# Attention with heads of 8 in a two-layer decoder: value products in four column groups, and sums as products with ones

## The chip, the cores and the metric

The kernel runs on one core of one Trainium2 chip, in a single launch. The core has TensorE (PE, with its weight loads listed as PEld), VectorE (DVE), ScalarE (ACT), GpSimd (POOL) and SyncE (SP), a shared SBUF of 128 partitions and the accumulators of TensorE, PSUM, in 8 banks of 128 x 512 float32. The metric is the time of one execution on the device in microseconds, lower is better; the time given is the median of three runs.

## The reference, cut to what matters

Two sequences of 256 tokens with 128 features (512 rows, kept as 4 tiles of 128 x 128) go through two decoder layers. Each layer is self-attention, cross-attention and a mixture of experts, and each of these is followed by a residual sum and a layer norm:

```
layer 0: A0  self-attention, 16 heads of 8, causal, position slopes, low-rank additions to the weights
         X0  cross-attention to a context of 2 x 512 rows, 16 heads of 64, one null key
         E0  8 experts of 256, the 2 best of each token
layer 1: A1  self-attention, 16 heads of 8, window of 64 keys and the 64 before
         X1  cross-attention, 16 heads of 8, causal with a padding mask (keys: 2 x 256 rows)
         E1  64 experts of 88, the 6 best of each token, at most 64 tokens each, and a shared expert
per head:  p = exp(s - max s);  o = (p @ v) / sum(p);   y = concat(o) @ Wo;   x = norm(x + y)
```

The change touches the three attentions with heads of 8 (A0, A1, X1), the loads at the start, and the last norm.

## The kernel before, in words

The five engine programs are written out by hand as five functions of one block, and every dependence between engines is a semaphore that one side raises and the other waits for. Nothing reorders the instructions: each engine takes them in the order of its program.

**Units.** An attention with heads of 8 is done in units of two heads, `g` = 0 to 47: 8 units for each sequence `j` = `g // 8`, two sequences for each of A0, A1, X1. A pipeline over steps `t` moves them: at step `t` TensorE computes the scores of unit `t` (A0 and X1: of two units at every second step, `score_two`, L668; A1: `score_a1`, L649), VectorE takes minima (`lows`, L1603 and L1592) and in A0 and X1 adds the mask, at step `t+1` ScalarE takes exponentials (`exps`, L1287), at step `t+2` TensorE turns them (`flip`, L680, two banks, 4 and 5) and ScalarE copies both turned tiles to SBUF (`flip_out`, L1297), and at step `t+3` TensorE multiplies them with the values (`attend`, L703) into bank 6. The scores of the two units of a round go to banks 0 to 3, so the next `score_two` waits until VectorE has read them (`att.neg`). Three rings of buffers hold the exponentials and the turned tiles.

**Value products and sums.** `v` is kept in `VM` (A0, A1) or `VX` (X1), 36 columns wide for each group of four heads: 32 of values (8 of them this head's, the rest zeros), and 4 that hold a single column of ones, which makes the sum of the head's exponentials. The output of one head pair goes to partitions 0 to 35 and 64 to 99 of bank 6, so two matmuls stand in two halves of the array's columns. A float32 matmul is two instructions (passes), each with its own weight load; a transpose is one.

**After 8 units** ScalarE copies bank 6 to SBUF (`heads_out`, L1309), TensorE turns it (`sums`, L726), VectorE takes reciprocals of the 32 sums of a row and spreads them over 256 columns (`inverted`, L1626, L1629), TensorE turns these back (`spread`, L733), VectorE multiplies (`divided`, L1636), TensorE multiplies with the output weights, padded with zero rows (`out_proj`, L744), VectorE adds the residual (`resid`, L1644) and norms. These steps are hung into the pipeline at fixed steps: `sums` at t = 11, `spread` at 12, `out_proj` at 13, and so on. Bank 6 is free for the next 8 units when `heads_out` is done.

**Around them.** In A0's last steps (t = 14 to 18) TensorE also makes the first keys, values and queries of X0 (L803, L809, L797), with a ScalarE copy after each. The start loads everything over SP's queue in a fixed order (L470 to L494), only the context over ScalarE's (L1272); TensorE waits for the constants before it turns `X` (L630), and the null-key weights of X0 (`null_weights`, L779, L782) wait for a VectorE step that stands behind the wait for seven small loads (`SMALL`). At the end VectorE adds the rows of 16 fetched experts (`blend`, L2085, 24 of them), then the scattered ones from bank 6 (L2105), and norms 4 tiles in one go (L1569 to L1581), with the root on GpSimd (L541).

## Time and profile before

| | us |
|---|---|
| median of 3 runs (434.95 to 438.36) | 437.83 |
| the profiled execution | 436.9 |
| its span, first to last instruction | 434.0 |
| TensorE busy | 397.1 (92%) |
| VectorE busy | 266.6 (61%) |
| ScalarE busy | 253.3 (58%) |
| GpSimd busy | 137.5 (32%) |

The stages follow one another: start to 11.6 us, A0 to 69.6, X0 to about 209, E0 to 254.9, A1 to 294.5, X1 to 337.8, E1 to the end. Matmuls are pipelined: a row of several matmuls lasts from the first start to the modelled end of the last, and the next row may start before that end, so the distance between two starts says what a group costs, not its length. The shares of busy time are means over stages with different limits.

### The profile page before, as it was taken

The numbers are of one execution on the slowest core, as the hardware profiler recorded it, in microseconds if no ns is written. First come the engines' busy times: TensorE is split into PE (matmuls) and PEld (weight loads), VectorE is DVE, ScalarE is ACT, GpSimd is POOL, SyncE is SP. The second block draws the span as 40 slices with busy tenths as digits, with TensorE's granted clock in tenths as the row PEclk, the third lists the DMA queues.
The fourth block names the chain that finished last, engine by engine and source line by source line (L and its number), as shares of the span: only waits on it lengthen the run. The fifth ranks groups of instructions, "written<-read, shape, count | busy, mean of one in ns | idle before, by whom it ended". The sixth has DMA issues, their size and how long they took to land.

```text
span 434.0 us, 9468 instructions
## 1 busy us (share of the span) xinstructions
PE 397.1 (92%) x3366; PEld 281.1 (65%) x3366; DVE 266.6 (61%) x944; ACT 253.3 (58%) x657; POOL 137.5 (32%) x183
## 2 busy tenths in 40 slices
PE   4798998999999999989998989998999989999993
PEld 3565665555666666556797967675566545878992
DVE  1458654786466444887647564556676695655666
ACT  1279975577557654567415357777998245454440
POOL 5000011948587883563013010010100000007770
PEclk9779999999999999999999999999999999999997
DMA  8940000100010022000030000000000000675531
GB/s 269 332 179 2 2 1 20 36 20 21 19 35 20 20 57 88 0 2 0 2 101 0 2 2 2 2 4 2 2 0 2 2 0 2 183 219 166 151 124 30
DMA packets 18321, 23.01 MB, mean 53 GB/s; under 512 B 2691, under 2 KB 16731, under 8 KB 18019
## 3 DMA queue, kind: packets, MB, share of 16 engines
q1 hardware_dynamic: 14291, 19.26, 14.3%
q10 hardware_dynamic: 3216, 1.57, 1.2%
q0 software_dynamic: 768, 1.57, 1.2%
q8 instruction: 27, 0.44, 0.4%
q14 instruction: 19, 0.16, 0.1%
HBM read 21.02 MB, written 1.38 MB: 52 GB/s over the span
## 4 chain that ended last, share of the span: by engine, by line
PE 67%; DVE 12%; ACT 9%; POOL 5%; issue 4%; DMA 1%; POOLq 0%; SPq 0%; DVEq 0%; ACTq 0%
PE ps L848 5%; PE ps L836 5%; PE ps L1233 5%; PE ps L821 5%; PE ps L680 4%; POOL region L571 4%; PE ps L987 3%; PE ps L703 3%; PE ps L1250 3%; PE ps L1205 3%; ACT region L1287 3%; DVE region L1603 3%; PE ps L976 3%; PE ps L1243 3%; PE ps L668 2%
## 5 line engine op out<-in xcount | busy, mean ns | idle before, releaser
L571 POOL TENSOR_SCALAR region<-region,XI 128x512 f32<-128x512 f32 x48 | 76.0, 1595 | 36.8 <-DVE XI L1722 36.7
L541 POOL TENSOR_TENSOR rstd<-ve,mhalf 128x2 f32<-128x2 f32 (+1 forms) x17 | 13.0, 767 | 183.8 <-DVE ve L1576 183.8
L1712 DVE CUSTOM_DVE_ANT_0 region<-ps,negpad,SN 128x512 f32<-128x512 f32 x64 | 46.2, 747 | 20.6 <-PE ps L821 20.5
L1287 ACT ACTIVATE region<-region,NM 128x128 f32<-128x128 f32 (+1 forms) x128 | 47.8, 451 | 7.3 <-DVE NM L1611 4.7
L1362 ACT ACTIVATE region<-region,XM 128x513 f32<-128x513 f32 x64 | 45.7, 719 | 0.7 <-DVE XM L1712 0.7
L1297 ACT COPY region<-ps 128x384 f32<-128x384 f32 (+1 forms) x96 | 38.0, 452 | 9.5 <-PE ps L680 9.5
L617 POOL DMA_INDIRECT VM<-expert_rows,row_i x24 | 25.3, 1052 | 52.6 <-DMA expert_rows<-region 45.6
L680 PE MATMUL ps<-cs,region 128*128 128x128 f32 x256 | 39.4, 288 | 1.8 <-ACT region L1297 1.6
L836 PEld LDWEIGHTS ps<-cs,region 128*128 128x128 f32 x256 | 28.6, 141 | 17.0 <-POOL region L571 7.9
L836 PE MATMUL ps<-cs,region 128*128 128x128 f32 x256 | 33.8, 275 | 3.8 <-POOL region L571 1.9
L680 PEld LDWEIGHTS ps<-cs,region 128*128 128x128 f32 x256 | 28.4, 144 | 13.0 <-issue 7.6
L821 PE MATMUL ps<-region 64*128 64x512 f32 x128 | 31.8, 615 | 0.0
L848 PE MATMUL ps<-region 128*64 128x256 f32 x256 | 31.2, 385 | 0.0
L1603 DVE CUSTOM_DVE_ANT_0 region<-ps,cs 128x128 f32<-128x128 f32 x64 | 19.1, 353 | 11.6 <-PE ps L668 11.5
L1734 DVE COPY region<-ps 128x512 f32<-128x512 f32 x32 | 22.0, 687 | 5.6 <-PE ps L836 5.5
L2074 DVE TENSOR_TENSOR HG<-GG,ps 88x128 f32<-88x128 f32 x32 | 9.1, 283 | 26.1 <-PE ps L1233 13.7
L1603 DVE CUSTOM_DVE_ANT_0 region<-ps,negrel 128x128 f32<-128x128 f32 x64 | 19.0, 353 | 9.8 <-PE ps L668 9.6
L1352 ACT ACTIVATE region<-ps 128x256 f32<-128x256 f32 x16 | 6.1, 384 | 30.9 <-PE ps L797 30.9
L703 PE MATMUL ps<-region,VM 128*36 128x64 f32 (+2 forms) x384 | 23.9, 259 | 0.0
L1374 ACT COPY region<-ps 128x512 f32<-128x512 f32 x32 | 18.5, 578 | 9.1 <-PE ps L836 9.1
L848 PEld LDWEIGHTS ps<-region 128*64 128x64 f32 x256 | 17.0, 136 | 9.6 <-issue 2.5
L1287 ACT ACTIVATE region<-ps,NM 128x128 f32<-128x128 f32 x64 | 18.7, 396 | 6.1 <-DVE NM L1592 6.1
(255 smaller groups left out, 811.0 us busy)
## 6 DMA issues: line engine op xcount, KB each, us to landing
x0ring<-in_w_x SPq DMA_DIRECT2D x16, 192.0 KB
w13r<-in_w_e SPq DMA_DIRECT2D x16, 176.0 KB
OC<-in_w_e SPq DMA_DIRECT2D x16, 176.0 KB
e0w<-in_w_e SPq DMA_DIRECT2D x1, 2048.0 KB
w2r<-in_w_e SPq DMA_DIRECT2D x16, 88.0 KB
wo_all<-in_w_e SPq DMA_DIRECT2D x16, 88.0 KB
hs<-in_halfs SPq DMA_DIRECT2D x1, 1024.0 KB
C<-in_ctx ACTq DMA_DIRECT2D x1, 512.0 KB, 4.1
```

The source lines that it names most:

```text
L571: last = nc.gpsimd.tensor_scalar(SR[:, v % HR, q, 0:S2], SR[:, v % HR, q, 0:S2], XI[:, v % HR, q:q + 1], None, ALU.mult)
L617: nc.gpsimd.indirect_dma_start(FETCH[:, j, :], None, expert_rows[:, :], bass.IndirectOffsetOnAxis(row_i[:, j:j + 1], 0)).then_inc(e1.fetch ...
L680: last = nc.tensor.transpose(ps[:, PT_BANK + k, j * P:(j + 1) * P], SRA[:, g % RING_A, k, j * P:(j + 1) * P], ident)
L703: last = nc.tensor.matmul(ps[64 * k:64 * k + VW, O_BANK, pair * T + span.start:pair * T + span.stop], v[:, 2 * pair + k, :], PTA[:, g % RI ...
L821: nc.tensor.matmul(ps[:, S_BANK + 2 * k + q, :], QC[rows, u % 2, q * P:(q + 1) * P], KC[rows, u % 2, :], start=True, stop=True).then_inc(x ...
L836: last = nc.tensor.transpose(ps[:, T_BANK + half, (kt % 2) * T + q * P:(kt % 2) * T + (q + 1) * P], SR[:, v % HR, q, kt * P:(kt + 1) * P], ...
L848: last = nc.tensor.matmul(ps[XD * k:XD * k + XD, XO_BANK, (u % 2) * T:(u % 2 + 1) * T], VC[:, u % 3, kt, k * XD:(k + 1) * XD], TR[(2 * u + ...
L1287: last = nc.scalar.activation(probs, ps[:, 2 * (g % 2) + k, cols] if stage == A1 else probs, ACT.Exp, bias=NM[:, g % RING_A, 2 * k + q:2 * ...
L1297: nc.scalar.copy(PTA[:, g % RING_A, k, 0:w], ps[:, PT_BANK + k, 0:w]).then_inc(att.flip_act, 1)
L1362: last = nc.scalar.activation(SR[:, v % HR, q, :], SR[:, v % HR, q, :], ACT.Exp, bias=XM[:, v % HR, q:q + 1], scale=-1.0, accum_out=XS[:, ...
L1603: last = nc.vector.tensor_tensor_reduce(out=SRA[:, slot, k, cols], in0=ps[:, bank + k, cols], in1=terms[:, cols], scale=1.0, scalar=3e38, ...
L1712: last = nc.vector.tensor_tensor_reduce(out=SR[:, v % HR, q, 0:S2], in0=ps[:, 2 * k + q, :], in1=negpad[:, b, :], scale=1.0, scalar=SN[:, ...
```

## The change

- **Value products** (`attend_two`): two units at every second step, at `t+4` instead of `t+3`. The 4 heads go to the 4 column groups of 32 of bank 6 (`VW` = 32), columns 0 to 255; the sums come from the same number of matmuls again, with a tile of ones (`ones`) instead of the values, into columns 256 to 511 of the same bank. So every sum stands 8 times, once beside each output feature.
- **Division**: `heads_out`, `sums`, `inverted` and `spread` are gone. `divided` is a reciprocal of 128 x 256 out of PSUM and one product of 128 x 256. `out_proj` has 2 matmuls in place of 4. What followed comes two steps earlier. Bank 6 is now free when `divided` is done.
- **Turned tiles**: in A0 and X1 VectorE copies the second tile of every odd unit (`by_dve`), ScalarE the other three of four.
- **Start**: the identity is loaded by itself and before `X`; A0's weights go over ScalarE's queue, the context over SP's; the null key's two loads come 5th and 6th and have a semaphore of their own. TensorE runs 14, 12 and 6 products of zeros around the first steps. The VectorE step for the null-key weights stands before the first `lows`.
- **End**: the last norm is done in two halves, the first after 21 of 24 blends.

The core of the diff:

```diff
+        def by_dve(g):
+            return stage_of(g) != A1 and g % 2 == 1
@@ sync
             sp.dma_start(lora_sb[:], lora).then_inc(ld.lora, 16)
+            sp.dma_start(cs[:, C_ID:C_KM], consts[:, C_ID:C_KM]).then_inc(ld.ident, 16)
             sp.dma_start(X[:], x.rearrange("(t p) d -> p t d", p=P)).then_inc(ld.x, 16)
-            sp.dma_start(cs[:, 0:C_NH], consts[:, 0:C_NH]).then_inc(ld.consts, 16)
-            sp.dma_start(wa0[:], w_a0).then_inc(ld.w_a0, 16)
+            sp.dma_start(cs[:, C_KM:C_NH], consts[:, C_KM:C_NH]).then_inc(ld.consts, 16)
+            sp.dma_start(nkv[:], null_kv).then_inc(ld.null, 16)
+            sp.dma_start(cs[:, C_NH:], consts[:, C_NH:]).then_inc(ld.null, 16)
...
@@ tensor
-            def attend(g):
+            def attend_two(g):
...
-                pe.wait_ge(att.flip_act, 2 * g + 2)
-                for c in range(T // W if stage == A1 else 2):
-                    for k in range(2):
...
-                        last = nc.tensor.matmul(
-                            ps[64 * k:64 * k + VW, O_BANK, pair * T + span.start:pair * T + span.stop],
-                            v[:, 2 * pair + k, :], PTA[:, g % RING_A, k, probs],
-                            start=False, stop=False, skip_group_check=True)
-                last.then_inc(att.heads, 1)
+                pe.wait_ge(att.flip_act, act_flips(g + 2))
+                if by_dve(g + 1):
+                    pe.wait_ge(att.flip_dve, dve_flips(g + 2))
+                for first in (0, T):
+                    for c in range(T // W if stage == A1 else 2):
+                        for i in range(4):
...
+                            last = nc.tensor.matmul(
+                                ps[32 * i:32 * i + 32, O_BANK, first + span.start:first + span.stop],
+                                ones[:, int(stage == A1 and c == 0), r, :] if first else v[:, i, :],
+                                PTA[:, (g + i // 2) % RING_A, i % 2, probs],
+                                start=False, stop=False, skip_group_check=True)
+                last.then_inc(att.heads, 2)
...
-                    if step_units(steps, t - 3) is not None:
-                        attend(steps[t - 3])
+                    g = step_units(steps, t - 4)
+                    if g is not None and g % 2 == 0:
+                        attend_two(g)
...
+            pe.wait_ge(const_ready, 1)
+            zeros_early(14)
             pe.wait_ge(ld.lora, 16)
...
+            zeros_early(12)
             pe.wait_ge(ld.x, 16)
+            pe.wait_ge(ld.ident, 16)
+            turn(X)
+            zeros_early(6)
             pe.wait_ge(ld.consts, 16)
-            turn(X)
@@ scalar
-                for k in range(2):
+                for k in range(1 if by_dve(g) else 2):
                     act.wait_ge(att.flipped, 2 * g + k + 1)
@@ vector
+            def flip_out(g):
+                if g >= RING_A:
+                    dve.wait_ge(att.heads, g - RING_A + 1)
+                dve.wait_ge(att.flipped, 2 * g + 2)
+                nc.vector.tensor_copy(PTA[:, g % RING_A, 1, :], ps[:, PT_BANK + 1, 0:BLK]).then_inc(att.flip_dve, 1)
...
             def divided(j):
-                dve.wait_ge(att.spread, j + 1)
-                nc.vector.tensor_tensor(OT[:], OS[:].rearrange("p s q -> p (s q)"), ps[:, Y_BANK, :],
-                                        ALU.mult).then_inc(att.divided, 1)
+                dve.wait_ge(att.heads, PAIRS_A * (j + 1))
+                nc.vector.reciprocal(RZ[:], ps[:, O_BANK, T:2 * T]).then_inc(att.inverse, 1)
+                dve.wait_ge(att.inverse, j + 1)
+                nc.vector.tensor_tensor(OT[:], RZ[:], ps[:, O_BANK, 0:T], ALU.mult).then_inc(att.divided, 1)
...
-            for j in range(3 * K1, NT * K1):
+            for j in range(3 * K1, 3 * K1 + 3):
+                blend(j)
+            dve.wait_ge(e1.added, PAIRS - FETCHED)
+            scattered_too(0)
+            norm_stats(nm.LAST_0, half(R, 0), EPS_POST)
+            for j in range(3 * K1 + 3, NT * K1):
                 blend(j)
             dve.wait_ge(e1.blended, NT * K1)
...
+            scattered_too(1)
+            norm_stats(nm.LAST_1, half(R, 1), EPS_POST)
+            norm_apply(nm.LAST_0, half(R, 0), half(X, 0))
+            norm_apply(nm.LAST_1, half(R, 1), half(X, 1))
```

How this moves the instructions, in three places. **TensorE in A0, from the flips before the last of the first sequence's value products to the out-projection** (L680/L689 turn the exponentials, L703/L715 are the value products, L726 `sums`, L668/L675 scores, L733 `spread`, L744/L743 `out_proj`). Before:

```order
L703 MATMUL ps<-region,VM 36x128 x2
L726 MATMUL ps<-cs,region 128x128 x4
L668 MATMUL ps<-region2,QT 128x128 x4
L668 MATMUL ps<-region2,QT 128x256 x4
L680 MATMUL ps<-cs,region 128x128 x6
L703 MATMUL ps<-region,VM 36x256 x2
L703 MATMUL ps<-region,VM 36x128 x2
L733 MATMUL ps<-cs,region 128x128 x4
L680 MATMUL ps<-cs,region 128x128 x6
L703 MATMUL ps<-region,VM 36x256 x2
L703 MATMUL ps<-region,VM 36x128 x2
L744 MATMUL ps<-wout,OT 128x128 x4
```

and with the change:

```order
L689 MATMUL ps<-cs,region 128x128 x6
L715 MATMUL ps<-region,VM 32x256 x4
L715 MATMUL ps<-region,VM 32x128 x4
L715 MATMUL ps<-region,ones 32x256 x4
L715 MATMUL ps<-region,ones 32x128 x4
L689 MATMUL ps<-cs,region 128x128 x6
L743 MATMUL ps<-wout,OT 128x128 x2
L675 MATMUL ps<-region2,QT 128x128 x4
L675 MATMUL ps<-region2,QT 128x256 x4
```

The two turns are gone, and the out-projection stands one flip behind the last value products and ahead of the next scores, so what it waits for holds up these scores.

**VectorE at the same place** (the ISA rows are the masked minima of one unit and the reads of an accumulator). Before, `inverted` behind the `lows` of a unit:

```order
L1603 ISA region,MN<-ps,cs 128x256
L1603 ISA MN 128x1
L1611 TENSOR_TENSOR NM<-MN,cs 128x4
L1626 RECIPROCAL RZ<-ps 128x32
L1629 COPY region<-RZ 128x8x32 x2
L1603 ISA region,MN<-ps,cs 128x128
L1603 ISA MN 128x1
```

and with the change:

```order
L1580 TENSOR_TENSOR NM<-MN,cs 128x4
L1603 RECIPROCAL RZ<-ps 128x256
L1605 TENSOR_TENSOR OT<-RZ,ps 128x256
L1572 ISA region,MN<-ps,cs 128x128
L1572 ISA MN 128x1
L1572 ISA region,MN<-ps,cs 128x256
L1572 ISA MN 128x1
L1572 ISA region,MN<-ps,cs 128x128
L1572 ISA MN 128x1
L1572 ISA region,MN<-ps,cs 128x256
L1572 ISA MN 128x1
L1580 TENSOR_TENSOR NM<-MN,cs 128x4
```

The long reciprocal and the product stand one unit earlier than `inverted` did, between the `lows` of the two units of a round.

**VectorE at the end.** Before:

```order
L2085 SCALAR_TENSOR_TENSOR R<-VM,w_k,R 128x128 x5
L2105 TENSOR_TENSOR R<-ps,R 128x512
L1569 BN_STATS st<-R 128x6 x4
L1573 BN_AGGR mv<-st 128x2 x4
L1576 TENSOR_SCALAR ve<-mv 128x4
L1581 TENSOR_SCALAR X<-R,mv,rstd 128x128 x4
```

and with the change:

```order
L2047 SCALAR_TENSOR_TENSOR R<-VM,w_k,R 128x128 x2
L2064 TENSOR_TENSOR R<-ps,R 128x256
L1542 BN_STATS st<-R 128x6 x2
L1546 BN_AGGR mv<-st 128x2 x2
L1549 TENSOR_SCALAR ve<-mv 128x2
L2047 SCALAR_TENSOR_TENSOR R<-VM,w_k,R 128x128 x3
L2064 TENSOR_TENSOR R<-ps,R 128x256
L1542 BN_STATS st<-R 128x6 x2
L1546 BN_AGGR mv<-st 128x2 x2
L1549 TENSOR_SCALAR ve<-mv 128x2
L1554 TENSOR_SCALAR X<-R,mv,rstd 128x128 x4
```

Three blends now stand behind the first read of the scattered sum in bank 6.

## Rows read from the trace of the kernel before

**Rows 1.** Windows: A0, A1, X1; stretch: length, busy time and instructions by engine, clock.

```profile
22.19:69.64 47.45, 43.71 (x395) 28.65 (x394) 28.94 (x167) 39.83 (x106) 2.96 (x7) 0.95 0.10 41
254.87:294.54 39.67, 36.33 (x597) 26.77 (x597) 20.24 (x46) 29.17 (x103) 2.87 (x4) 1.00 0.01 2
294.54:337.90 43.36, 39.51 (x409) 25.89 (x409) 28.56 (x168) 37.24 (x101) 2.15 (x3) 1.00 0.01 2
```

**Rows 2.** Chain of waits, start: start us, us, what.

```profile
1.64 5.14 DMA cs<-in_consts
...
13.26 2.58 issue
15.84 2.91 PE ps L779 x16
18.75 3.51 PE ps L782 x16
```

**Rows 3.** Windows of one microsecond, start: the last number but two is the clock.

```profile
17.00:18.00 1.00, 1.00 (x7) 0.70 (x5) 0.96 (x7) 0.00 (x0) 0.00 (x0) 0.50 1.05 392
27.00:28.00 1.00, 1.00 (x10) 0.57 (x10) 0.57 (x5) 1.00 (x4) 0.00 (x0) 1.00 0.00 0
```

**Rows 4.** Timeline, A0 with the clock up: start us, us, engine, line, what.

```profile
49.56 0.94 PE L668 MATMUL ps<-region,QT 32*128 32x128 f32 x16
...
50.43 0.87 PE L680 MATMUL ps<-cs,region 128*128 128x128 f32 x6
...
51.23 0.85 PE L703 MATMUL ps<-region,VM 128*36 128x256 f32 x8
...
52.01 0.65 PE L733 MATMUL ps<-cs,region 128*128 128x128 f32 x4
...
55.12 0.94 PE L668 MATMUL ps<-region,QT 32*128 32x128 f32 x16
```

**Rows 5.** Timeline, end of A0: last exponentials, first scores of X0.

```profile
60.91 1.49 ACT L1287 ACTIVATE region<-region,NM 128x128 f32<-128x128 f32 x4 [0.15 <-DVE NM L1611]
...
69.64 1.99 PE L821 MATMUL ps<-region 64*128 64x512 f32 x8
```

**Rows 6.** Groups of instructions by shape: count, busy us, mean ns, idle before.

```profile
L1722 DVE RECIPROCAL XI<-XS 128x2 f32<-128x2 f32 x32 | 5.3, 165 | 20.4 <-ACT region L1362 20.4
L1626 DVE RECIPROCAL RZ<-ps 128x32 f32<-128x32 f32 x6 | 2.1, 357 | 12.0 <-PE ps L726 12.0
L1807 DVE RECIPROCAL GS<-EZ 128x16 f32<-128x16 f32 x2 | 0.5, 253 | 0.1
L1644 DVE TENSOR_TENSOR R<-ps,XB 128x256 f32<-128x256 f32 x4 | 1.7, 424 | 2.9 <-PE ps L744 2.7 <-DVE T L1952 0.2
L1297 ACT COPY region<-ps 128x384 f32<-128x384 f32 x64 | 27.3, 478 | 4.5 <-PE ps L680 4.5
```

**Rows 7.** The page's groups: the masked minima of A0, four a unit.

```profile
L1603 DVE CUSTOM_DVE_ANT_0 region<-ps,cs 128x128 f32<-128x128 f32 x64 | 19.1, 353 | 11.6 <-PE ps L668 11.5
```

**Rows 8.** Timeline, A1: value products of one unit, and the next scores.

```profile
273.32 0.64 PE L703 MATMUL ps<-region,VM 128*36 128x64 f32 x16
273.90 0.67 PE L649 MATMUL ps<-region,QT 32*64 32x128 f32 x16
```

**Rows 9.** Weight loads: the group of L703 (A0, A1), and the timeline in A1.

```profile
L703 PEld LDWEIGHTS ps<-region,VM 128*36 128x36 f32 x384 | 14.0, 112 | 9.4 <-issue 6.3
...
273.32 0.48 PEld L703 LDWEIGHTS ps<-region,VM 128*36 128x36 f32 x16 [0.17 <-issue]
```

**Rows 10.** Timeline, the end.

```profile
424.79 2.05 PE L1250 MATMUL ps<-YS,e0w 128*128 128x128 f32 x16
...
425.24 1.90 DVE L2085 SCALAR_TENSOR_TENSOR R<-VM,w_k,R 128x128 f32<-128x128 f32 x5
...
429.54 1.04 POOL L541 TENSOR_TENSOR rstd<-ve,mhalf 128x4 f32<-128x4 f32 x1 [6.46 <-DVE ve L1576]
430.62 1.11 DVE L1581 TENSOR_SCALAR X<-R,mv,rstd 128x128 f32<-128x128 f32 x4 [1.23 <-POOL rstd L541]
```

More of the change, by code:

```diff
@@ L292, in decoder @@
             w_a0 = sem("load_w_a0")
+            ident = sem("load_ident")
+            null = sem("load_null")
             ctx = sem("load_ctx")
@@ L333, in decoder, with norm_slots @@
             (CN0, CN1, A0_0, PRE_0, A0_1, PRE_1, OUT_0, POST_0, OUT_1, POST_1, E0_0, E0_1, A1_0, A1_1, X1_0, X1_1,
-             LAST) = range(17)
-        NORM_TILES = (4, 4) + 14 * (2,) + (4,)
+             LAST_0, LAST_1) = range(18)
+        NORM_TILES = (4, 4) + 16 * (2,)
+        def norm_slots(n):
+            first = 2 if n == nm.LAST_1 else 0
+            return range(first, first + NORM_TILES[n])
         def normed(n, tiles=None):
@@ L403, in place_of, with dve_flips, act_flips @@
             return seq_of(g) % B, g % 2, g % PAIRS_A // 2
+        def by_dve(g):
+            return stage_of(g) != A1 and g % 2 == 1
+        def dve_flips(g):
+            return sum(by_dve(i) for i in range(g))
+        def act_flips(g):
+            return 2 * g - dve_flips(g)
         def step_units(steps, t):
@@ L513, in _ @@
             for half in range(2):
-                sp.wait_ge(ln_done, normed(nm.LAST, 2 * half + 2))
+                sp.wait_ge(ln_done, normed(nm.LAST_1 if half else nm.LAST_0))
                 sp.dma_start(tiles_out[:, 2 * half:2 * half + 2], X[:, 2 * half:2 * half + 2]).then_inc(stored, 16)
@@ L594, in _ @@
             pool.wait_ge(x0.heads, UNITS)
-            nc.gpsimd.memset(region[:, 5632:5632 + 2304], 0.0).then_inc(vm_zero, 1)
-            pool.wait_ge(vm_zero, 3)
-            for b in range(B):
-                for r in range(4):
-                    last = nc.gpsimd.memset(VX[:, b, r, :, :, 32 + r:33 + r], 1.0)
-            last.then_inc(const_ready, 1)
+            nc.gpsimd.memset(region[:, 5632:5632 + 8 * 8 * VW], 0.0).then_inc(const_ready, 1)
             root(nm.E0_0)
@@ L619, in _ @@
                                                  ).then_inc(e1.fetched[tile], 16)
-            root(nm.LAST)
+            root(nm.LAST_0)
+            root(nm.LAST_1)
         @block.tensor
@@ L742, in out_proj, with zeros_early @@
                 for t in range(2):
-                    for pair in range(2):
-                        last = nc.tensor.matmul(ps[:, Y_BANK, t * P:(t + 1) * P],
-                                                OT[:, pair * T + t * P:pair * T + (t + 1) * P], wout[:, j // B, pair, :],
-                                                start=(pair == 0), stop=(pair == 1))
+                    last = nc.tensor.matmul(ps[:, Y_BANK, t * P:(t + 1) * P], OT[:, t * P:(t + 1) * P], wout[:, j // B, :],
+                                            start=True, stop=True)
                 last.then_inc(att.y, 1)
+            def zeros_early(n):
+                for _ in range(n):
+                    nc.tensor.matmul(ps[:, 1, 0:P], zh[:], zh[:], start=True, stop=True)
+            pe.wait_ge(const_ready, 1)
+            zeros_early(14)
             pe.wait_ge(ld.lora, 16)
@@ L1751, in _ @@
                 x0_lows(2 * u)
-                if u == 0:
-                    divided(1)
                 if u >= 1:
@@ L1973, in _ @@
             gate_peak(0)
-            inverted(5)
+            divided(5)
             two_parts(0)
-            divided(5)
             gate_scores(0)
@@ L2119, in t @@
         return a(name).T
-    def by_pairs(w):
-        rows = np.zeros((2, 2, 64, P), np.float32)
-        rows[:, :, 0:32] = w.reshape(2, 2, 32, P)
-        return rows.reshape(2, P, P).transpose(1, 0, 2)
     consts, halfs = shape_constants()
```

246 lines of the change are left out of this document (91 added, 155 removed).

## The prediction

> **What bounds the kernel now.** I read the windows of the stages first. TensorE is busy 43.7 of 47.4 us in A0, 36.3 of 39.7 in A1 and 39.5 of 43.4 in X1; ScalarE follows in A0 and X1 with 39.8 and 37.2, VectorE has 28.9 and 28.6 [rows 1]. So A1 is TensorE's alone, while A0 and X1 are a ring of three engines of which none is full: there a saving on one engine counts only where the others don't wait for something else. X0, E0 and the experts of E1 aren't touched. Second, the chain of waits at the start: the constants land at 6.78 us, the scores are then done at 13.26, and TensorE idles 2.58 us until the small loads let VectorE make the null-key operands; the null-key weights take 2.91 and 3.51 us [rows 2]. Third, the clock: in these microseconds it is granted at 0.50 (1.2 of 2.4 GHz), and at 27 us it is 1.00 [rows 3]. Fourth, single groups by the distance of their starts, the places where a sequence ends, and the tail.
>
> **Start.** Four savings, by the clock and the gap. (1) `X`, the identity and the weights now stand behind 0.28 MB less than the first turn waited for, since the context goes last: about 1.2 us. (2) The idle 2.58 us go: the null-key loads have their own semaphore, and the VectorE step is ahead of the first `lows`; its 0.5 us hide under the first scores. (3) The zeros fill TensorE's waits at the start, and from the null-key weights on I take the full clock: 6.42 us become 3.2 [rows 2, 3]. (4) The next scores and two flips, 0.87 and 2 x 0.80 at full clock [rows 4], stood at half of it: -2.5. Sum -9.5; I take **-9.0**, as VectorE (two units of minima, 1.3 us each, a norm application of 1.1 between) then sets this round. Bounds: -3.8 if the clock comes as late as before ((1) and (2) only), -11 if it is up before the projections. The loads that are now later (context, masks) are needed by VectorE and ScalarE some microseconds after they land.
>
> **Value products, A0 and X1.** A pass of 128 columns costs 0.107 us by itself (6 transposes last 0.87, 4 last 0.65: 0.11 each [rows 4]). The 8 passes of a unit hold 1,536 columns, 1.28 us one after the other, and take 0.78 (52.01 - 51.23): two at a time, 0.64, and 0.14 around them. Two units now have 32 passes, 6,144 columns, 5.12 us: four at a time 1.28 + 0.14 = 1.42, two at a time 2.70; before 2 x 0.78 = 1.56. No row shows four streams of 128 rows at once; the scores show four of 32 rows (16 passes, 3,072 columns, 2.56 us alone, in 50.43 - 49.56 = 0.87 [rows 4]), that is four at a time with 0.23 around. I take 1.42, a saving of 0.14 a pair that I count at nothing in A0, and keep 2.70 as a bound.
>
> **Division.** Removed for each sequence: ScalarE's copy of 512 columns, about 0.6 after the 0.478 of 384; two turns on TensorE, 0.65 each by the row and 0.58 with their overlap [rows 4]; VectorE's 0.36 and two copies, about 0.5; half of the out-projection's 8 passes (0.65 + 4 x 0.11 = 1.1, to 0.55). Added: a reciprocal of 256 columns. Reciprocals of 2, 16 and 32 columns take 165, 253 and 357 ns [rows 6]: 6.3 and 6.5 ns a column, so 0.165 + 254 x 0.0063 = 1.77 us. Bounds: 0.42, what a sum of this shape takes, and 2.86, 8 times the 357 ns. I take 1.77, since three rows lie on one line; with the product (0.42, as that sum) `divided` is 2.2 us. The Trainium skill ("VectorE: DVE Perf Modes", "The DVE is not a fixed-function vector unit") says that reciprocal is an iterative divide with a repeat count of 8; at its 0.96 GHz an estimate from that is 8.3 ns a column, and the sum would be 0.4 us worse at each of six places. The rows' 6.3 ns decide.
>
> What waits for it: the out-projection, which stands ahead of the next scores on TensorE, and the second unit of the round on VectorE. Round at a sequence's end in A0: scores 0.87, flip 0.80, `attend_two` 1.42, `divided` 2.2, `lows` of the second unit 1.3 (four minima of 353 ns, a little overlapped [rows 7]), signals 0.1: 6.7 us; before 55.12 - 49.56 = 5.56 [rows 4]. With the next round's residual and norm: **+1.5**.
>
> **Copies by VectorE.** 8 copies each in A0 and X1 leave ScalarE (478 ns [rows 6]) and cost VectorE about 0.45. They stand right behind the second `lows` of a round, while TensorE does the next scores (0.87), so they hide; ScalarE's 3.8 us are worth something only where it is last.
>
> **End of A0.** Keys, values and queries of X0 come two steps earlier, out of the drain. Before, the last exponentials end at 62.40 and the scores of X0 start at 69.64: 7.2 us [rows 5]. Now: a query and null copy 0.5, flip 0.8, one copy of 0.48 (the other beside it), `attend_two` 1.42, signals and a query projection 0.8: 4.0, so -3.2. The norms no longer stand between the last two rounds' minima: the last exponentials come 2 us earlier. `divided` (2.2) stands ahead of X0's first minima on VectorE, where before 0.86 stood, and 0.69 of the product is gone behind them: +0.6. Together **-4.6** (bounds -7, -1).
>
> **A1.** The value products of a unit cost 273.90 - 273.32 = 0.58 us [rows 8]: 16 passes of 64 columns, 0.85 us alone, 0.43 two at a time, and 0.14. A pair now has 64 passes, 3.41 us alone, 0.85 four at a time: 1.0 at best. But a pass is a load and a matmul, and the 16 loads of a unit stand (480 - 112) / 15 = 25 ns apart, one lasting 112 ns [rows 9]. 64 x 25 ns + 0.14 = **1.75**, in place of 1.16. The high bound is 64 times the whole 0.58 / 16 = 36 ns: 2.3. I take the middle one, a spacing really seen. Eight pairs: +4.7. At the sequence's end -1.7 (two turns, half an out-projection) and +1.1 for the wait for `divided`, which nothing hides on TensorE. **+4.1** (bounds -2, +8.5). The Trainium skill speaks against this part: "TensorEngine Tiling (Array Packing)", "Performance Considerations", warns not to take the tiling factor from a dimension that's already small, a matmul of one column having the latency of one of 60. By its 60 cycles, an estimate of 25 ns at 2.4 GHz, the sum is the one taken; no faster spacing is shown by a row.
>
> **X1.** Pairs -0.14 each, two sequence ends with -1.7 of TensorE's work each, against the wait: at the passage from A1 the second unit's minima stand behind `attend_two` (1.75) and `divided`, which I work out as 2.6 us later for the next round, and as +1.2 at the middle sequence end, as in A0. Rounds between, ScalarE's and TensorE's, gain 0.3 to 1. Net **-0.5** (bounds -4, +3). Before the gate `divided` is 0.65 us longer than the three pieces it replaces, of which the missing turns hide half: **+0.3**.
>
> **Tail.** The last scatter ends at 426.84 [rows 10]. Before, VectorE's blends run beside it and 4.9 us later the norm's application ends (431.73). Sum and statistics of four tiles take 429.54 - 427.14 = 2.4, half of it about 1.4, since the small instructions don't halve. Now three blends (0.38 each, 1.90 / 5) stand behind the wait for the scatter: 1.4, blends 1.1, 1.4 again, root about 0.8 of 1.04, half the application 0.6, signals 0.4: 5.7. **+0.8**.
>
> **Sum.** -9.0 + 1.5 - 4.6 + 4.1 - 0.5 + 0.3 + 0.8 = -7.4 on the profiled execution's 436.9: 429.5. The median of the runs is 0.9 higher than that execution: **430.4**.
>
> **Rivals.**
> - *Only two column groups stream at once* (15%). For: no row shows more with 128 rows. Against: the four row groups of the scores. 1.28 us more on each of 16 pairs in A0 and X1, 20.5 us; TensorE's idle time there is 3.7 + 3.9 us, so about 13 come onto the path: 443.5, slower than before. It decides from about 0.5 us more a pair, where the gain is used up.
> - *The clock comes no earlier* (15%): products of zeros don't count as work, or the gaps between them are enough. For: the half clock held through 10 us of matmuls [rows 2, 3]. -3.8 in place of -9.0: 435.6.
> - *A1 pays 36 ns a pass* (10%): 8 x 0.55 more: 434.8.
> - *More comes out* (13%): in A1 the passes run at 1.0 us a pair, -6; or X1 follows its relieved engines, -4. About 422. For the first the Trainium skill ("TensorEngine Tiling (Array Packing)", "Key Properties") says that different tiles can load and multiply in parallel; no run here shows it at this size.
> - My forecast, 425 to 434 by itself: 47%.
>
> About 1% (4.4 us) is what a measurement of this kernel can tell from no change. Faster by more, under 433.5: the forecast and the fourth rival, 60%. Within: the second and third, 25%. Slower: the first, 15%. The range leaves out most of the first rival: 422 to 440.
>
> **What would show it.** In the profile after: null-key weights in about 3.2 us with the clock at 1.00 by then; value products of a pair 1.4 us in A0, 1.75 in A1; a reciprocal of 1.8 us with TensorE idle 1 us ahead of the out-projection; scores of X0 at about 57 us; A1 4 us longer, X1 the same; from the last scatter to the end 0.8 more. Wrong if a pair in A0 costs 2.7, or if the half clock lasts to 20 us.

## The result, and the profile after

| | before | changed |
|---|---|---|
| median of 20 runs each, us | 436.35 (434.95 to 438.42) | 434.29 (428.96 to 437.27) |
| profiled execution, its span, mean clock | 436.9, 434.0, 0.983 | 434.73, 432.9, 0.977 |

The ratio is 0.994 (95% interval 0.9918 to 0.9961): faster by 0.6%, some 2 us, where 7.4 less was forecast. The ratio compares fast runs only, since some executions of either kernel (5 of these 20 of the changed one) are a per cent or so longer, so it can differ a little from the quotient of the medians. In a second measurement, beside the experiments below, it was 433.72 and 0.9939 (0.991 to 0.9969).

The timelines of both kernels give each part by the distance between the starts of the same scores. The parts add up to the difference of the spans.

| part | forecast | measured |
|---|---|---|
| start to the third scores (28.89; 20.52) | -9.0 | -8.4 |
| from there to A0's last scores (55.12; 51.45) | +1.5 | +4.7 |
| from there to X0's third scores (83.36; 77.60) | -4.6 | -2.1 |
| A1 (254.87 to 294.54; 249.12 to 290.95) | +4.1 | +2.2 |
| X1 (294.54 to 337.90; 290.95 to 336.12) | -0.5 | +1.8 |
| up to the last gated product (423.43; 421.77) | +0.3 | +0.1 |
| tail | +0.8 | +0.6 |
| sum | -7.4 | -1.1 |

The windows of the changed kernel, with the columns of [rows 1]: A0, A1 and X1 as there, and three stretches inside them.

```profile
20.52:63.34 42.82, 36.30 (x473) 24.93 (x473) 29.38 (x151) 31.16 (x83) 2.41 (x3) 0.96 0.18 72
249.12:290.95 41.83, 35.75 (x793) 26.87 (x793) 21.02 (x44) 28.36 (x101) 2.87 (x4) 0.92 0.01 3
290.95:336.12 45.17, 37.17 (x561) 25.71 (x560) 33.95 (x172) 33.62 (x93) 2.15 (x3) 0.96 0.01 2
44.00:47.00 3.00, 3.00 (x27) 1.79 (x29) 2.86 (x18) 2.29 (x7) 0.70 (x1) 0.50 0.01 3
277.00:282.00 5.00, 5.00 (x89) 3.82 (x88) 2.52 (x9) 2.93 (x10) 1.44 (x2) 0.50 0.01 3
297.00:300.00 3.00, 3.00 (x22) 1.96 (x22) 2.55 (x15) 1.97 (x5) 0.71 (x1) 0.51 0.00 0
```

TensorE has less to do in A1 and X1 than in [rows 1] (35.75 against 36.33, 37.17 against 39.51), and both stages are longer: it stands idle 6.1 and 8.0 us in place of 3.3 and 3.9, and three stretches run at the lower level of its clock (0.50, 1.2 GHz), where before A1 and X1 show 1.00 throughout, and A0 from 28 us on. Each follows an idle time at a sequence's end. The first, in A0, on TensorE:

```profile
38.69 0.62 PE L715 MATMUL ps<-region,ones 128*32 128x256 f32 x12
39.24 0.88 PE L689 MATMUL ps<-cs,region 128*128 128x128 f32 x6
41.69 0.68 PE L743 MATMUL ps<-wout,OT 128*128 128x128 f32 x4 [1.57 <-issue]
42.85 0.94 PE L675 MATMUL ps<-region,QT 32*128 32x128 f32 x16 [0.47 <-DVE MN L1572]
43.72 1.35 PE L689 MATMUL ps<-cs,region 128*128 128x128 f32 x6
44.85 0.63 PE L701 MATMUL ps<-hs,zh 128*128 128x512 f16 x1
45.42 1.51 PE L715 MATMUL ps<-region,VM 128*32 128x256 f32 x16
46.70 1.16 PE L715 MATMUL ps<-region,ones 128*32 128x256 f32 x16
47.79 1.12 PE L810 MATMUL ps<-CNT,x0ring 128*128 128x512 f32 x2
...
50.36 1.16 PE L816 MATMUL ps<-x0ring,CNT 128*128 128x128 f32 x8 [0.78 <-ACT region L1337]
51.45 0.94 PE L675 MATMUL ps<-region,QT 32*128 32x128 f32 x16
```

And VectorE's timeline beside it:

```profile
39.38 1.76 DVE L1603 RECIPROCAL RZ<-ps 128x256 f32<-128x256 f32 x1 [0.79 <-PE ps L715]
41.17 0.42 DVE L1605 TENSOR_TENSOR OT<-RZ,ps 128x256 f32<-128x256 f32 x1
41.51 0.28 DVE L1572 CUSTOM_DVE_ANT_0 region<-ps,cs 128x128 f32<-128x128 f32 x1
...
42.73 0.16 DVE L1580 TENSOR_TENSOR NM<-MN,cs 128x4 f32<-128x4 f32 x1
```

The out-projection waits for the division, and the next scores for minima that stand behind it: together 2.04 us idle. The round with this wait in it, from the scores at 36.13 to those at 42.85, lasts 6.72 us, as forecast (6.7). What was not forecast is the next one. There six turns take 1.35 us (0.88 at full clock), the first products of a pair 1.51 (0.86). With the keys and values of X0 (L810, L816) the round from 42.85 to 51.45 lasts 8.60 us; its counterpart in [rows 4] took 5.56. In A1, on TensorE, the same:

```profile
271.47 0.65 PE L715 MATMUL ps<-region,VM 128*32 128x64 f32 x32
271.94 0.63 PE L715 MATMUL ps<-region,ones 128*32 128x64 f32 x32
272.50 0.67 PE L656 MATMUL ps<-region,QT 32*64 32x128 f32 x16
...
276.65 1.20 PE L743 MATMUL ps<-wout,OT 128*128 128x128 f32 x4 [2.90 <-DVE OT L1605]
...
280.31 1.08 PE L715 MATMUL ps<-region,VM 128*32 128x64 f32 x32
```

The 64 passes of a pair cost 272.50 - 271.47 = 1.03 us, where two units of [rows 8] cost 1.16; it is the end of the sequence that is dear. Behind the wait the four passes of the out-projection take 1.20 us (0.68 at full clock) and the scores 1.13 (0.67). VectorE there first has X1's keys, then the division:

```profile
272.37 1.91 DVE L1627 TENSOR_SCALAR region<-ps,vec,cs 128x256 f32<-128x256 f32 x4 [0.63 <-ACT region L1304]
274.19 1.75 DVE L1603 RECIPROCAL RZ<-ps 128x256 f32<-128x256 f32 x1
275.98 0.42 DVE L1605 TENSOR_TENSOR OT<-RZ,ps 128x256 f32<-128x256 f32 x1
```

The end, on VectorE, which answers to [rows 10]:

```profile
425.22 0.42 DVE L2064 TENSOR_TENSOR R<-ps,R 128x256 f32<-128x256 f32 x1 [0.90 <-PE ps L1235]
...
426.56 1.12 DVE L2047 SCALAR_TENSOR_TENSOR R<-VM,w_k,R 128x128 f32<-128x128 f32 x3
...
430.03 0.60 DVE L1554 TENSOR_SCALAR X<-R,mv,rstd 128x128 f32<-128x128 f32 x2 [0.38 <-POOL rstd L552]
```

### The profile page after: what moved, and what is told of

Its sections match the earlier page's. It is cut to its first block, busy times and chain, and to the rows that moved or that the text cites. A ratio compares the mean times of both kernels' runs of the same rounds, so it can differ in the third digit from the quotient of the medians.

```text
span 432.9 us, 10414 instructions
## 1 busy us (share of the span) xinstructions
PE 389.4 (90%) x3838; PEld 279.8 (65%) x3838; DVE 278.5 (64%) x950; ACT 244.3 (56%) x635; POOL 137.0 (32%) x176
## 4 chain that ended last, share of the span: by engine, by line
PE 66%; DVE 15%; ACT 7%; POOL 5%; issue 3%; DMA 2%; SPq 1%; POOLq 0%; DVEq 0%; ACTq 0%
PE ps L855 5%; PE ps L843 5%; PE ps L1218 5%; PE ps L715 5%; PE ps L689 5%; PE ps L828 4%; POOL region L582 4%; PE ps L1235 4%; PE ps L987 3%; DVE region L1572 3%; PE ps L1190 3%; PE ps L976 3%; PE ps L816 3%; PE ps L675 3%; PE ps L1228 3%
## 5 line engine op out<-in xcount | busy, mean ns | idle before, releaser
L689 PE MATMUL ps<-cs,region 128*128 128x128 f32 x256 | 40.9, 295 | 1.4 <-ACT region L1282 1.2
L1282 ACT COPY region<-ps 128x384 f32<-128x384 f32 (+1 forms) x80 | 32.1, 441 | 14.6 <-PE ps L689 14.2
L843 PEld LDWEIGHTS ps<-cs,region 128*128 128x128 f32 x256 | 28.6, 141 | 17.0 <-POOL region L582 7.9
L689 PEld LDWEIGHTS ps<-cs,region 128*128 128x128 f32 x256 | 29.4, 147 | 12.9 <-issue 9.1
L843 PE MATMUL ps<-cs,region 128*128 128x128 f32 x256 | 33.8, 275 | 3.8 <-POOL region L582 1.9
L816 PEld LDWEIGHTS ps<-x0ring,CNT 128*128 128x128 f32 x128 | 15.5, 191 | 7.6 <-issue 5.0
```

Of the source, the lines that this page charges most:

```text
L689: last = nc.tensor.transpose(ps[:, PT_BANK + k, j * P:(j + 1) * P], SRA[:, g % RING_A, k, j * P:(j + 1) * P], ident)
L816: last = nc.tensor.matmul(ps[:, bank, t * P:(t + 1) * P], CNT[:, b * S2 + t * P:b * S2 + (t + 1) * P], x0ring[:, u % WRING, 2, :], start=T ...
L843: last = nc.tensor.transpose(ps[:, T_BANK + half, (kt % 2) * T + q * P:(kt % 2) * T + (q + 1) * P], SR[:, v % HR, q, kt * P:(kt + 1) * P], ...
L1282: nc.scalar.copy(PTA[:, g % RING_A, k, 0:w], ps[:, PT_BANK + k, 0:w]).then_inc(att.flip_act, 1)
```

## Experiments

All are edits of the changed kernel, unless another is named; "before" in a ratio is the kernel before on the same chip. The runs come from five chips, on which the kernel before has medians of 436.1 to 437.4 us; a difference of about 1 us between two times from different chips is not clear of noise.

### The products of values, group by group

```diff
-                for first in (0, T):
-                    for c in range(T // W if stage == A1 else 2):
-                        for i in range(4):
+                for i in range(4):
+                    for first in (0, T):
+                        for c in range(T // W if stage == A1 else 2):
```

> The value products of a pair are issued group by group in place of turn by turn: all passes of one column group, then the next. Same passes, same results. Theory A, passes stream together only where neighbours in the queue lie in different column groups: then a pair of A0 takes about 5 us in place of 1.44 and of A1 3.5 in place of 1.03, some 60 us more in all, 490 to 500. Rival B, a pass costs its weight load and the floor of a matmul whatever its neighbour: A1 stays at 1.0 to 1.2 a pair, and the total within 5 us of 434.

475.9 us in one run. A pair of A1 goes from 270.09 to 273.20, 3.11 us in place of 1.03, a pair of A0 from 22.06 to 25.52, 3.46 in place of 1.44. Theory A in kind, two thirds of it in size: passes stream beside each other where neighbours in the queue use different column groups.

### The clock behind the wait

```diff
             def out_proj(j):
+                for _ in range({0: 7, 2: 13, 3: 12}.get(j, 0)):
+                    nc.tensor.matmul(ps[:, Y_BANK, :], zh[:], hs[:, G_ONE:G_ONE + 512], start=True, stop=True)
                 pe.wait_ge(att.divided, j + 1)
```

> Ahead of the wait for the division, products with zeros (0.22 us each at full clock, 7, 13 and 12 of them) fill the idle TensorE at the ends of the first sequence of A0 and of both of A1; nothing else changes. Theory A, the half clock behind the wait is a cost of its own: 1.9 us in A0 (a round of score, flips and value products 1.9 us longer than the same work elsewhere), about 3 behind the first wait of A1 and 1 behind the second come back, with the clock at 1.00 in 43:48, 276:283 and 296:300; 434.3 - 5 = 429. Rival B, the wait alone costs, and what stands behind it has slack for the slower clock: the waits stay as long as they are, 433.5 to 435.

432.20 us, ratio 0.992 (0.9892 to 0.9948). The waits end when they did, and the two stretches are now at full clock:

```profile
42.00:48.00 6.00, 5.22 (x65) 3.26 (x66) 5.73 (x33) 4.71 (x12) 1.39 (x2) 1.00 0.01 4
...
272.00:284.00 12.00, 11.61 (x234) 7.88 (x232) 6.89 (x15) 7.57 (x27) 1.44 (x2) 1.00 0.01 3
```

The first stretch holds the round of A0 behind the wait, the second the end of A1's first sequence; in the changed kernel both have 0.50 in them. The round of A0 falls from 8.60 to 6.98 us (41.89 to 48.87). At the third place theory A missed: the zeros keep the clock at 1.00 to 296 us, but behind the next idle time (0.87 us) it is at 0.51 and 0.50 from 297 to 300. It fell also at 316 to 321 and 338 to 341 us, where the changed kernel's profile kept it, so the medians show 1.5 of the 5.

One profile doesn't show that the zeros did it: in the run with the loads in the old order (below), which has no zeros in this wait, the clock stays at 1.00 too and the A0 round takes the same 6.98 us. The runs do show it. The granted clock has a median of 0.988 over this kernel's 12 runs and of 0.976 over the changed kernel's 20. So a half clock behind the wait is a cost of its own, 1.6 us in A0's round; how much of it an execution pays depends on where the clock falls.

### The division left out

```diff
-                nc.vector.reciprocal(RZ[:], ps[:, O_BANK, T:2 * T]).then_inc(att.inverse, 1)
+                nc.vector.tensor_copy(RZ[:], ps[:, O_BANK, T:2 * T]).then_inc(att.inverse, 1)
```

> The reciprocal of 128x256 (1.76 us) is replaced by a plain copy of the same tile (0.42 by the product's row): the division is left out, its waits and everything else stay. It prices the division at all six sequence ends. Theory A, six times 1.34 us lie on the path and the idle stretches, then 1 us, no longer cost the clock: -8 and -5, with the clock at 1.00 through A1: 421 to 424. Rival B, only the wait: -8 at most, 426 to 428, with the half clock still there. Rival C, off the path: 433 to 434.

424.51 us, 0.977 (0.9723 to 0.9818). 9.2 less than the changed kernel, between theory A and rival B; rival C is refuted. Six times 1.34 are 8.0, but the time can't all be put down to them: the median clock rose from 0.976 to 0.984 with it. So most of the reciprocals lie on the path; whether all six do isn't separated from the clock. In the profile the clock still fell (means of 0.55 to 0.64 at 249 to 253, 275 to 277 and 291 to 295 us), so only a part of theory A's second half came.

### X0's projections back in the drain

```diff
-                if t == 12:
+                if t == 14:
                     pe.wait_ge(att.resid, 1)
                     project_k(0, Y_BANK)
```

and so the four steps after it, and ScalarE's copies of their results.

> In A0, the key, value and query projections for X0 and the turn between them go two steps later, on TensorE and ScalarE, to where they stood before the change: in the drain behind the last scores. Nothing else changes. Theory A, work moved out of the drain is paid for where it lands (the round from 42.85 lasts 8.6 us, with 2.3 us of these projections in it): that round shortens by 1.5 to 2.3, the drain from 51.45 to the scores of X0 grows by 3 to 4, net +1 to +2, so the move was worth 1 to 2 and not the 3.2 of the prediction: 435.5 to 436.5. Rival B, the move hid all of its 3.2 us and the long round is the clock's and the division's: +3.2, 437.5.

433.68 us (0.9937, 0.991 to 0.9965) beside 433.72: no difference. On TensorE:

```profile
41.68 0.94 PE L675 MATMUL ps<-region,QT 32*128 32x128 f32 x16 [0.47 <-DVE MN L1572]
47.70 0.94 PE L675 MATMUL ps<-region,QT 32*128 32x128 f32 x16 [0.20 <-DVE MN L1572]
...
62.10 1.13 PE L828 MATMUL ps<-region 64*128 64x512 f32 x4 [0.47 <-ACT region L1333]
```

The round takes 6.0 in place of 8.6, the drain 14.4 in place of 11.9. What the move takes out of the drain it puts into a round that has no room for it; neither theory had it at nothing.

### The yardstick

> The changed kernel itself, on the same chip as the other three of this group: the yardstick for them. 433 to 435.

433.72 us, 0.9939. Its profile has third scores at 19.42 and X0's first at 62.15, and keeps the full clock behind a 2.90 us wait at 275 us, but not in A0 nor at 290 us. Here are this wait and the window of A1:

```profile
275.36 0.68 PE L743 MATMUL ps<-wout,OT 128*128 128x128 f32 x4 [2.90 <-DVE OT L1605]
...
247.84:286.84 39.00, 32.94 (x792) 24.74 (x793) 21.03 (x44) 28.29 (x101) 2.86 (x4) 1.00 0.01 4
```

So the same kernel with the same wait takes 39.00 us for A1 at full clock, and 41.83 where the clock falls behind it: the half clock is worth 2.8 us there.

### VectorE's copies

```diff
         def by_dve(g):
-            return stage_of(g) != A1 and g % 2 == 1
+            return False
```

> ScalarE copies all four turned tiles of a pair in A0 and X1, as before the change; VectorE none. Theory A, ScalarE sets the steady rounds of A0 and X1 (two exponentials 3.0 us and four copies 1.7 to 1.9 in a round of 3.9), so eight rounds of each stage's sixteen grow by 0.5 to 0.9: +8 to +12, 443 to 446. Rival B, VectorE's copies are what lengthens the rounds at sequence ends, which then shorten by 1 each: +4, 438. Rival C, TensorE sets the rounds: no change.

434.56 us (0.9985, 0.9946 to 1.0023), 0.8 over the yardstick by the medians and 2.0 by the ratios, whose intervals overlap: nearest to rival C. X1's rounds last 3.9 us in both, which is TensorE's own work; ScalarE is full (12.00 of the 12 us from 302 us) and no later.

### The start

Three kernels: the loads in the old order; no products with zeros; both.

```diff
             sp.dma_start(lora_sb[:], lora).then_inc(ld.lora, 16)
-            sp.dma_start(cs[:, C_ID:C_KM], consts[:, C_ID:C_KM]).then_inc(ld.ident, 16)
             sp.dma_start(X[:], x.rearrange("(t p) d -> p t d", p=P)).then_inc(ld.x, 16)
+            sp.dma_start(cs[:, C_ID:C_KM], consts[:, C_ID:C_KM]).then_inc(ld.ident, 16)
...
-            zeros_early(14)
...
-            zeros_early(12)
```

> The loads go back to the order and the queues of the kernel before (X ahead of the identity, the query-key-value weights fourth on SyncE's queue, the null key's data and weights later, the context on ScalarE's); the products with zeros and all else stay as changed. Theory A, most of the start's 8.4 us is the order of the loads: third scores at 26 to 28 us, 438 to 440. Rival B, it is the clock: they start at 22 to 23, and the whole at 435 to 437.

> The 32 early products with zeros are left out; the loads' order and all else stay as changed. Theory A, the clock of the start is theirs: the half clock lasts past 16 us as in the kernel before, third scores at 24 to 26 us, 438 to 440. Rival B, the earlier loads alone give TensorE work soon enough: within 1 us of the changed kernel, 433 to 435.

> Both parts of the start undone at once: the loads' old order and queues and no products with zeros; all else as changed. Each alone kept third scores at 19.9 and 20.6 us. Theory A, either of them is enough for a full clock by 20 us, and without both the half clock lasts as in the kernel before: third scores at 26 to 28.5 us, the whole 4 to 8 over the changed kernel, 438 to 442. Rival B, neither matters and the 8 us come from something else that moved (the null key's weights, which no longer wait for all small loads): 434 to 435.

434.45, 435.07 and 436.06 us (ratios 0.9959, 0.9969, 0.9986); third scores at 19.91, 20.58 and 21.52 us. TensorE with both undone:

```profile
12.54 2.54 PE L783 MATMUL ps<-wo_all,region 128*16 128x128 f32 x16
15.01 1.95 PE L786 MATMUL ps<-nk,region 128*128 128x2 f32 x16
16.88 0.94 PE L675 MATMUL ps<-region,QT 32*128 32x128 f32 x16
```

Loads and zeros are worth 1 to 2 us of the 8.4: all three theories A missed, and the times lie near their rivals' or 1 us outside them. The null key's weights start with no idle time ahead of them, and by the lengths of the rows the clock comes up within the first of them, without a zero: 2.54 and 1.95 us, where [rows 2] have 2.91 and 3.51, and then scores of 0.94 where the kernel before took 1.67. (I go by lengths, since the granted clock reads 1.00 from the first instruction on, over scores at 10.94 us that take 1.66.) Two things are left that none of the three undoes. The identity stays a load of its own, so that the first turn starts at 6.25 us in place of 6.91. And the null key's VectorE step waits for its own two loads, not for all seven small ones, so that the 2.58 us of idle time of [rows 2] goes, and with it the half clock that lasted past 26 us. That this is most of the 8.4 follows by elimination; it wasn't undone by itself.

The changed kernel's own profile isn't free of the half clock: it is at 0.50 from 17 to 20 us, and its third scores come at 20.52, where the yardstick's come at 19.42.

### The last norm over four tiles

```diff
-            scattered_too(0)
-            norm_stats(nm.LAST_0, half(R, 0), EPS_POST)
...
-            norm_apply(nm.LAST_0, half(R, 0), half(X, 0))
-            norm_apply(nm.LAST_1, half(R, 1), half(X, 1))
+            norm_stats(nm.LAST, R, EPS_POST)
+            norm_apply(nm.LAST, R, X)
```

> The last blends, sum and norm are done over four tiles at once, as before the change; all else stays as changed. The prediction has the halves at +0.8. Theory A: 0.5 to 0.8 less than the changed kernel, 433, and 8.3 from the last gated product to the end of the norm's application in place of 8.86. Rival B, the first half overlaps the scatter: no difference or 0.5 more.

433.03 us (0.9933, 0.9899 to 0.9968). From the last gated product (420.70) to the end of the application (429.00) 8.30 us, against 421.77 to 430.63, 8.86: the halves cost 0.6.

### The order at the sequence's end

One thing: the division one step later, behind the next minima, and out-projection, residual and norms after it.

```diff
-                if t == 10:
-                    divided(0)
+            def end_a0(t):
+                if t == 11:
+                    divided(0)
...
-                if t == 11:
+                if t == 12:
                     resid(0)
```

end_a0 is called between the minima of a step and VectorE's copy; A1 and X1 have the same edit at their ends.

> The division goes one step later on VectorE, behind the next unit's minima (and ahead of its copy of a turned tile), and the out-projection, the residual, the norms and all that follows them one step later on every engine, at the ends of four sequences (first of A0, both of A1, first of X1). Theory A, the 2.2 us of the division between value products and out-projection leave TensorE idle, and the idle stretch costs the clock: now scores and flips stand in it. Waits of 2.0, 2.9, 2.8 and 1.6 us go nearly away, and the half clock with them: -8, of which the end of A0 gives 1 back since X0's first keys come a step later: 427. Rival B, the chain through ScalarE and VectorE sets these rounds and TensorE's idle time is slack: -2, 432. Rival C, the later steps push the drain of A0 and the start of X1: no gain, 434.

432.60 us, 0.9959 (0.9928 to 0.9991). It gains in A0 and A1 (X1's first scores at 284.24) and gives it back at the passage:

```profile
288.04 0.94 PE L675 MATMUL ps<-region,QT 32*128 32x128 f32 x16 [1.84 <-DVE MN L1572]
...
290.38 0.68 PE L743 MATMUL ps<-wout,OT 128*128 128x128 f32 x4 [0.59 <-issue]
...
294.28 1.66 PE L675 MATMUL ps<-region,QT 32*128 32x128 f32 x16 [2.56 <-DVE MN L1572]
```

Now residual and statistics (1.3 us) stand between the minima on which the scores of 294.28 wait. The other thing alone, residual and norms behind two more units' minima:

```diff
-                if t == 11:
+                if t == 13:
                     resid(0)
...
-                if t in (11, 19, 29):
+                if t in (11, 21, 31):
                     j = (t - 3) // 8 + 1
```

> The changed kernel with one thing moved: at the ends of the first sequence of A0, the second of A1 and the first of X1 the residual and the norms, with what follows them on TensorE and ScalarE, go two steps later, so that VectorE does the minima of the next two units first. The division stays in its place, VectorE keeps its copies, no products with zeros. Theory A, the 1.3 us of residual and statistics stood between minima on which the next scores wait: three times 1.3 and the half clock that goes with a shorter wait, 428 to 430. Rival B, the division in front of the minima is the whole loss, and the norms' place only matters once it has gone: 432.5 to 434.

434.29 us, 0.996 (0.9934 to 0.9987): nothing. Both together (`divided(0)` at step 11, `resid(0)` at 13, and so at the other ends):

> The run with division and norms later and no products with zeros (424.8), but VectorE copies one of the four turned tiles of every pair in A0 and X1, as in the changed kernel, around the sequence ends too. Theory A, minima, division and norms on VectorE are one chain, and it takes the division and the norms both behind the minima to free the scores; a copy is 0.55 of it at six places, at most 2: 425 to 427. Rival B, the copies are the third part that it takes, because flips behind a copy that waits for the division hold TensorE: 430 to 432.

427.47 us, 0.9822 (0.9777 to 0.9867): 6.3 less than the yardstick, from parts worth 1.1 and nothing. Some of this may be the clock: its median is 0.990 here, 0.9765 in the yardstick, 0.983 and 0.979 in the two parts. How much comes from the shorter waits themselves and how much from the clock isn't separated. With ScalarE copying around the sequence ends besides, and then with 14 products with zeros in waits:

```diff
-            return stage_of(g) != A1 and g % 2 == 1
+            return stage_of(g) != A1 and g % 2 == 1 and g not in (9, 11, 33, 35, 41, 43)
...
+                    if t == 20 and g == 34:
+                        hold(6)
```

> The run with division and norms later and ScalarE's copies (423.9), without its 14 products with zeros. Theory A, the gain is the order of VectorE's work and the zeros add only clock: 1 to 3 slower, 425 to 427. Rival B, the zeros hold the clock in the two long waits of A1 and at the passage, worth half of the gain: 428 to 430.

> As the run with ScalarE's copies and the later division, and at the ends of the first sequence of A0, the second of A1 and the first of X1 the residual and the norms (and what follows them on TensorE and ScalarE) go one more step later, behind the next minima. Theory A, what holds the scores there (2.6 us idle ahead of the second scores of X1, 2.1 at its middle) is VectorE's chain of minima, division, residual 0.4 and statistics 0.9: each of the two waits shortens by 1.2, and A0's by as much: 3 us less than that run, 428 to 429. Rival B, the drain of A0 and X1's queries come too late in return: 431 to 433.

424.82 (0.9755, 0.9707 to 0.9803) and 423.91 us (0.9721, 0.9668 to 0.9773): six copies are worth 2.6 (theory A of the run with the copies had at most 2), the zeros about 1, which is within the noise. X1 of the first of the two, in a window:

```profile
281.44:323.34 41.90, 35.27 (x561) 24.78 (x560) 31.64 (x168) 34.85 (x97) 2.15 (x3) 1.00 0.01 2
```

41.90 in place of 45.17, with the same 561 matmuls, at a clock of 1.00 in place of 0.96. An earlier step, with the norms only one step later, had shown that the copies and zeros don't do it alone:

> The later division and out-projection (as in the run with both one step later), with ScalarE instead of VectorE copying the turned tiles of the units 9, 11, 33, 35, 41 and 43 (those around three sequence ends), and 2, 6 and 6 products with zeros in the waits left ahead of the second sequence of A0, the second of A1 and the second scores of X1. Theory A, at a sequence end VectorE is the bound and its load, 2.2 us of division, 0.55 a copy, 2 of norms, is what holds the next scores; with the copies gone and the clock held: -1 in A0, -3 at the passage to X1 against the run with the later division alone (432.6), -1 in X1: 427 to 429. Rival B, ScalarE is as full there and the copies only change place: 431 to 433.

431.86 us, 0.9906 (0.9871 to 0.9942). And the fastest, with the last norm whole and zeros around the last out-projection; then that one with all copies on ScalarE:

```diff
+            hold(4)
             out_proj(5)
+            keep_busy(6)
             pe.wait_ge(att.resid, 6)
```

> The run with division and norms later and ScalarE's copies, and besides the last norm over four tiles at once and 4 and 6 products with zeros in the two waits around the last out-projection. Theory A, 0.5 from the norm, and up to 1.7 from a half clock that fell in those waits in that run's profile: 422 to 423. Rival B, 424.

> The fastest version so far (422.2), with ScalarE copying all four turned tiles everywhere. In the changed kernel that cost 0.8. Theory A, with the sequence ends mended TensorE sets the steady rounds all the same (3.9 us of its own work): 422 to 423.5. Rival B, ScalarE's 1.4 us more a pair now shows at ten rounds: 427 to 430.

422.20 us (0.9687, 0.9645 to 0.973) and 423.53 (0.9724, 0.9678 to 0.977). The best version is 3.1% under the kernel before, and VectorE's copies are worth 1.3 in it.

## Why the prediction was wrong

- **Start, -9.0: right in size (-8.4), not in cause.** The full clock came, but not from the products of zeros, on which the prediction counted; they and the loads are 1 to 2 us of it. That the size fits is in part luck. The sign "the half clock lasts to 20 us" was nearly met, by a half clock from 17 to 20 us that no term had.
- **A pair's value products in A0, 1.42: right** (22.42 to 23.86, 1.44). The reciprocal of 128x256 at 1.77: right (1.76). The other estimate beside it, 8.3 ns a column or 2.13 us, from the repeat count of 8 in the Trainium skill ("VectorE: DVE Perf Modes"; the sentence stands under "First, the fixed hardware budget"), doesn't agree with the trace. Two column groups only: refuted, all four stream. The round at A0's sequence end, 6.7: right (6.72).
- **A1, 1.75 a pair: wrong by 0.72**, 5.8 us on eight pairs, on the good side. A pass costs 1.03 / 64 = 16 ns. The spacing of 25 ns was [rows 9]'s with two groups in turn. The prediction took the 60 cycles of the Trainium skill ("TensorEngine Tiling (Array Packing)", "Performance Considerations") as a floor for every pass; the trace disagrees with this reading where the passes go to four groups in turn. The fourth rival's first half, 1.0 us a pair, came true, and the kernel still isn't at 424 (430.4 - 6; its "about 422" follows from neither of its halves).
- **"+1.1 for the wait for `divided`": the first step that failed.** A1 measured +2.2; with -1.0 for the products (8 times 1.03 - 1.16) and the forecast's -1.7, the end of its sequence costs 4.9, not 1.1. Of this 2.8 are the half clock (41.83 against the yardstick's 39.00) and 2.1 the wait. TensorE waits 2.90, because the division stands behind X1's keys on VectorE (272.37 to 274.19), and the stretch behind runs at 1.2 GHz. The prediction priced the wait from the end of the value products, and not from when VectorE gets to it; and it had the clock as a matter of the start only. That A1's sum came within 2 us of the forecast is luck: 5.8 too much for the passes against 3.8 too little for the wait.
- **X1, -0.5: measured +1.8.** The rounds at its two sequence ends are 2.1 and 1.5 us longer than before (290.95 to 296.88 against 294.54 to 298.34; 314.30 to 321.02 against 317.64 to 322.84), near the forecast 2.6 and 1.2. But -1.7 of TensorE's work was taken off at each of them besides, in rounds in which TensorE waits (2.81 us ahead of 295.72). The other five rounds gain 2.3, and the last stretch to the gate loses 0.5.
- **"End of A0, -4.6", the second.** Its -3.2 took keys, values and queries out of the drain and costed them at nothing where they land. Moving them back changes nothing (433.68 against 433.72). They land in the round from 42.85, which is 3.0 us longer than its counterpart; 1.6 of that go with the clock. So A0's rounds have +4.7 in place of +1.5, and the drain -2.1 in place of -4.6.
- **Clock.** The changed kernel's median clock was 0.976 over 20 runs and 0.9765 over 12, the kernel before's 0.988 beside the latter. Among the changed kernel's own runs the span falls with the clock, from 435.5 at 0.973 to 427.1 at 0.986; a line through them has 3.4 to 4.1 us per 0.01. By it 0.012 are 4 to 5 us, most of what is missing. That is an inference from runs, not an experiment, and the kernel before doesn't bear it out: its runs at 0.994 to 0.996 have a median span of 434.6 us, longer than the 431.0 of those at 0.991 and 0.992. What the clock costs depends on the place where it falls. The experiment with the held clock gave 1.5.
- **Gate and tail, +0.3 and +0.8: right** within 0.3.

What stays open: at which waits the clock falls. The same 2.90 us wait cost it in one profile of the changed kernel and not in another.

## What to carry to other kernels

Where a value must cross to another engine and back before the next matmul, look at what is queued in front of it there, and put it behind whatever the next matmuls wait on; with two such pieces on one engine, moving one may show next to nothing until both have moved (1.1 and 0 alone, 6.3 together, with a higher clock too). Work moved out of a drain is to be costed where it lands. And an idle TensorE can cost more than its idle time: price 2 to 3 us of waiting with the slower stretch that may follow it.

## What the runs showed of the hardware

Float32 matmuls of 32-column weights with 64 columns to stream, issued to four column groups in turn, take 16 ns each (1.03 / 64), weight load included, and 49 ns (3.11 / 64) when neighbours share a group. A reciprocal of 128x256 out of PSUM takes 1.76 us, four times the product of the same shape (0.42). After idle times of 1.6 to 2.9 us at the sequence ends the granted clock was 0.50 for 3 to 6 us, in some executions and not in others (2.90 us ahead of the out-projection of A1: lost in one profile, kept in another), and came back by itself under steady work.
